# Cross-attention and routed feed-forward on eight cores: value tiles 1 to 5 computed whole in odd slots instead of two thirds in an odd and one third in an even slot

## The chip, the cores and the metric

The program runs on 8 cores of one Trainium2 chip. Each core takes one of the 8 batch elements, with no exchange between cores. The metric is device microseconds of the slowest core, as the median over several executions. Profiles show one execution, core by core; the page is that of the slowest core, here core 4.

## The reference

For each batch element: a layer norm of x (224 x 512), cross-attention with 16 heads of 32 to a context of 750 rows, with an additive bias and a key mask, then a feed-forward layer that picks the two nearest of 32 prototypes and applies their low-rank maps.

```python
q = (query @ w_q.T + b_q).reshape(B, T, H, D)
k = (key @ w_k.T + b_k).reshape(B, S, H, D)
v = (value @ w_v.T + b_v).reshape(B, S, H, D)
scores = jnp.einsum('bthd,bshd->bhts', q * SCALING, k)
scores = scores + attn_bias[None]
scores = jnp.where(key_padding_mask[:, None, None, :], NEG_INF, scores)
attn = jax.nn.softmax(scores, axis=-1)
out = jnp.einsum('bhts,bshd->bthd', attn, v).reshape(B, T, E)
return out @ out_proj_w.T + out_proj_b
...
x = x + _L0_xattn_ref(_layernorm(x, axis=-1), ctx_1024, ctx_1024, ...)
x = x + _L0_ffn_ref(_layernorm(x, axis=-1), L0_ffn_prototypes, L0_ffn_B, ...)
```

## The kernel before

Every engine has one program, written out by hand, and runs it strictly in that order. Waits are semaphores. Matrix products are made in three passes over a high and a low part of each operand.

The middle of the program is a loop of 32 **slots** (`for w in range(UNITS)`, line 1220 on TensorE, 558 on ScalarE, 896 on VectorE). A slot handles one unit: one head and one half of the query rows, 112 x 750 scores. Four heads with one half make a quarter.

- TensorE, in slot w: `turn(w, 0)` and `turn(w, 1)` (line 1092), three transposes each, of the unit's exponentials, into two PSUM banks `prob_ps`; in even slots then `quarter_scores` (line 1070), 12 matmuls that make half of the next quarter's scores; then `value_steps` (line 1020), so many matmuls of the value projection as a table says; then the norms of the prototypes (slot 11) and the weighted sums `weigh` (from slot 11 on).
- ScalarE, in slot w: `exp(w + 1)` (line 460, the instruction is L462), `copy(w)` of the second half of the transposes (line 466, L474), every fourth slot `widen` of the inverse sums (L483), and `values(s)` (line 456, L458), the eviction of value tile s, in the slot in which the table ends that tile.
- VectorE, in slot w: an `add` of scores and bias (L676, with the running minimum), `copy(w)` of the first half of the transposes (L715), a second `add`, and in some slots the finishing of attention outputs, among them `attended_low` (line 734, L738).

`turn(w, 0)` waits for `exp(w)`. `turn(w, j)` also waits until the copies of slot w-1 have emptied its bank. In slots 7 and 9 `turn(w, 1)` begins with the turning of a quarter's inverse sums (L1127), which waits for `widen`. The value projection has 6 tiles of 125 context rows, 12 matmuls each (L1037), that go to PSUM banks `side_ps` and `out_ps`. Tile 0 is made ahead of the loop. `VALUE_CUTS` (line 70) is the table: slot w computes the steps from entry w to entry w+1. The same table puts `values(s)` into the program of ScalarE:

```python
if w + 1 < len(VALUE_CUTS):
    for s in range(ST):
        if VALUE_CUTS[w] < 3 * KT * (s + 1) <= VALUE_CUTS[w + 1]:
            values(s)
```

Beside this GpSimd splits the weights of later stages into high and low parts as their transfers land, and at last the biases of the feed-forward layer (L424, L426). The end of its work hangs on those transfers and not on the slots.

Of the kernel before, what the change touches and what calls it, by code (L numbers as in the profile page):

```python
# [66 lines left out]
K_TILES = 2 * NG  # L67
SHARED_CHUNKS = (1, KT - 1)
QUERY_UNITS = {0: 3}
VALUE_CUTS = (12, 12, 20, 24, 32, 36, 44, 48, 56, 60, 68, 72)  # L70

# [6 lines left out]
def build(nc, x, ctx_t, bias, mask, w_in_t, b_in, w_out_t, b_out, protos_t, fb_t, fa_t, f_bias, temp, out):  # L80
    with ExitStack() as ctx:
# [355 lines left out]
        def _(eng):  # L437
# [18 lines left out]
            def values(s):  # L456
                eng.wait_ge(value_acc_ready, s + 1)
                nc.scalar.activation(v_sb[:, s, :], value_bank[s][0:SW, :], ACT.Copy).then_inc(v_ready, 1)  # L458
# [99 lines left out]
            for w in range(UNITS):  # L558
# [13 lines left out]
                if w == NORMS_UNIT:  # L572
                    eng.wait_ge(p2_ps_ready, 1)
                    nc.scalar.activation(p2[:, :], side_ps[0:TW, 0:NP], ACT.Copy).then_inc(p2_ready, 1)
# [4 lines that stand above are left out]
# [378 lines left out]
        def _(eng):  # L957
# [62 lines left out]
            def value_steps(m0, m1):  # L1020

                for m in range(m0, m1):
                    s, r = divmod(m, 3 * KT)
                    k, (a, c) = r // 3, PASSES[r % 3]
                    if m in (0, 3, 6, 9):
                        eng.wait_ge(wv_ready, m // 3 + 1)
                    if r == 0:

                        if s == 0:
                            eng.wait_ge(q_ready, 1)  # L1030
                        elif s == 1:
                            eng.wait_ge(v_ready, 1)
                        elif s == 2:
                            eng.wait_ge(q_ready, NG)
                        else:
                            eng.wait_ge(v_ready, s - 1)
                    last = nc.tensor.matmul(value_bank[s][0:SW, :], (ctx_hi, ctx_lo)[a][:, k, s * SW:(s + 1) * SW],  # L1037
                                            (w_hi, w_lo)[c][VALUE][:, k, :], start=(r == 0), stop=(r == 3 * KT - 1))
                    if r == 3 * KT - 1:
                        last.then_inc(value_acc_ready, 1)  # L1040
# [29 lines left out]
            def quarter_scores(q, f):  # L1070

                g, c = QUARTERS[q]
                if f:
                    eng.wait_ge(half_added, HG * (q + 1))
                elif q:
                    eng.wait_ge(added, HG * q)
                if q == 0 and f == 0:
                    eng.wait_ge(k_ready, K_TILES)
                if f == 0:
                    eng.wait_ge(q_ready, g + 1)  # L1080
                eng.wait_ge(k_ready, 2 * g + f + 1)
                for n, (a, b) in enumerate(PASSES):
                    for h in range(HG):
                        rows = slice(h * D, (h + 1) * D)
                        last = nc.tensor.matmul(score_bank[h][0:TW, 0:SH[f]],  # L1085
                                                (q_hi, q_lo)[a][rows, g, c * TW:(c + 1) * TW],
                                                (k_hi, k_lo)[b][rows, g, SO[f]:SO[f] + SH[f]],
                                                start=(n == 0), stop=(n == NBLK - 1))
                        if n == NBLK - 1:
                            last.then_inc(scored[h], 1)  # L1090
# [125 lines left out]
            quarter_scores(0, 0)  # L1216
            value_steps(0, VALUE_CUTS[0])
            quarter_scores(0, 1)
            query(2)
            for w in range(UNITS):  # L1220
# [3 lines left out]
                if h % 2 == 0 and q + 1 < NG * TC:  # L1224
                    quarter_scores(q + 1, h // 2)
                if w + 1 < len(VALUE_CUTS):
                    value_steps(VALUE_CUTS[w], VALUE_CUTS[w + 1])
                if w in QUERY_UNITS:
# [83 lines left out]
```

## Time and profile before

| | us |
|---|---|
| median of 3 runs | 127.32 (127.01 to 127.56) |
| profiled execution, its own time | 127.46 |
| span of the slowest core (core 4) in it | 125.7 |
| spans of the eight cores | 124.3 to 125.7 |
| TensorE matmul busy | 117.9 (94%) |
| TensorE weight load busy | 98.1 (78%) |
| VectorE busy | 85.0 (68%) |
| ScalarE busy | 74.6 (59%) |
| GpSimd busy | 49.2 (39%) |

The profiled execution's own time is that of the whole launch on the device; the span runs from the first to the last instruction of a core. Times in rows count from the start of the span. A "slot" is not marked in the trace; it is found by its six transposes of L1100. Where matmuls follow one another the distance between two starts tells more than the length of one, as a matmul's record goes on after the next has begun.

### The profile page before, as it was taken

What the parts mean: (1) busy time and instruction counts of PE and PEld (TensorE: products, weight loads), DVE (VectorE), ACT (ScalarE), POOL (GpSimd) and SP (SyncE); (2) the same over time, 40 slices, a digit from 0 to 9 for tenths busy, and PEclk for the clock granted to TensorE, in tenths of its full rate; (3) what the DMA queues carried; (4) which work ended last, traced back from release to release, by engine and by line L of the source; (5) the groups of instructions that cost most, each with busy time, mean ns of one, the idle gap of its engine ahead of it and who ended that gap; (6) DMA issues with size and microseconds to landing.
All of it is one profiled execution on the core that took longest, in us unless ns stands there. A gap on an engine that the chain in (4) does not pass through costs nothing.

```text
span 125.7 us, 3111 instructions; the slowest of 8 cores (124.3 to 125.7 us)
## 1 busy us (share of the span) xinstructions
PE 117.9 (94%) x1155; PEld 98.1 (78%) x1155; DVE 85.0 (68%) x277; ACT 74.6 (59%) x173; POOL 49.2 (39%) x76
## 2 busy tenths in 40 slices
PE   6959999999989999999999997999998999999990
PEld 6948999996779888788787765877686886886790
DVE  0017872889885767466485888898988665678751
ACT  0735276897096386585867599397887876132300
POOL 3000147369934998089505995000000001676000
PEclk9999999999999999999999999999999999999999
DMA  3999999920197001800081000000000000000022
GB/s 88 203 253 285 288 254 239 291 52 0 33 289 228 3 0 37 297 5 0 0 286 53 0 5 3 5 0 0 5 0 0 0 5 3 10 0 0 0 73 73
DMA packets 7009, 10.57 MB, mean 84 GB/s; under 512 B 1297, under 2 KB 3314, under 8 KB 6994
## 3 DMA queue, kind: packets, MB, share of 16 engines
q1 hardware_dynamic: 6274, 9.22, 26.5%
q10 hardware_dynamic: 720, 1.15, 3.9%
q8 instruction: 9, 0.15, 0.5%
q14 instruction: 6, 0.05, 0.1%
HBM read 9.92 MB, written 0.46 MB: 83 GB/s over the span
## 4 chain that ended last, share of the span: by engine, by line
PE 80%; DMA 6%; issue 5%; DVE 3%; ACT 3%; ACTq 0%; DVEq 0%
PE prob_ps L1100 16%; PE side_ps L1037 10%; PE score_ps L1085 9%; PE out_ps L1117 7%; PE score_ps L1017 6%; DMA ctx_flat<-in_ctx_t 6%; PE out_ps L1037 5%; PE prob_ps L1017 4%; PE score_ps L1142 3%; PE out_ps L1169 2%; PE out_ps L963 2%; PE side_ps L1169 2%; PE score_ps L1194 2%; PE side_ps L1194 2%; ACT scores L462 2%
## 5 line engine op out<-in xcount | busy, mean ns | idle before, releaser
L462 ACT ACTIVATE scores<-scores,neg_max 112x750 f32<-112x750 f32 x32 | 29.3, 917 | 7.6 <-DVE neg_max L676 7.6
L1100 PEld LDWEIGHTS prob_ps<-ident,scores 112*125 112x125 f32 x192 | 25.1, 188 | 6.6 <-issue 3.4
L1100 PE MATMUL prob_ps<-ident,scores 112*125 112x112 f32 x192 | 28.2, 279 | 1.8 <-ACT scores L462 0.9
L676 DVE CUSTOM_DVE_ANT_0 scores<-score_ps,bias_sb,half_max 112x374 f32<-112x374 f32 x32 | 18.2, 603 | 4.2 <-PE score_ps L1085 4.2
L676 DVE CUSTOM_DVE_ANT_0 scores<-score_ps,bias_sb 112x376 f32<-112x376 f32 x32 | 16.4, 544 | 3.5 <-PE score_ps L1085 3.5
L715 DVE COPY probs<-prob_ps 125x336 f32<-125x336 f32 x20 | 10.1, 505 | 7.0 <-PE prob_ps L1100 6.9
L339 POOL TENSOR_SCALAR v<-squares_sum 112x1 f32<-112x1 f32 x2 | 0.4, 192 | 29.9 <-ACT bo_row L594 29.9
L474 ACT ACTIVATE probs<-prob_ps 125x336 f32<-125x336 f32 x20 | 8.9, 445 | 3.4 <-PE prob_ps L1100 3.3
L329 POOL TENSOR_TENSOR w_lo<-w_flat,w_hi 128x512 fp32r<-128x512 f32 x8 | 10.3, 1287 | 0.7
L862 DVE TENSOR_TENSOR ctx_lo<-ctx_flat,ctx_hi 128x750 fp32r<-128x750 f32 x4 | 3.7, 936 | 7.8 <-ACT ctx_hi L512 7.8
L327 POOL TENSOR_SCALAR w_hi<-w_flat 128x512 fp32r<-128x512 f32 x8 | 5.0, 621 | 9.6 <-DMA w_flat<-in_fa_t 6.0
L1017 PE MATMUL score_ps<-ctx_hi,w_first 128*128 128x376 f32 (+1 forms) x32 | 8.5, 337 | 0.0
L1117 PE MATMUL out_ps<-probs,w_flat 125*32 125x112 f32 x240 | 7.8, 263 | 0.0
L715 DVE COPY ctx_flat<-prob_ps 125x336 f32<-125x336 f32 x12 | 6.1, 506 | 1.7 <-PE prob_ps L1100 1.3
L1085 PE MATMUL score_ps<-kh_flat,q_hi 32*112 32x376 f32 (+1 forms) x64 | 6.9, 420 | 0.3 <-DVE neg_max L676 0.3
L384 POOL TENSOR_TENSOR rstd<-veps,minus_half 112x2 f32<-112x2 f32 x1 | 1.9, 1857 | 13.5 <-DVE veps L872 13.5
L1017 PE MATMUL prob_ps<-ctx_hi,w_first 128*128 128x376 f32 (+1 forms) x16 | 5.6, 361 | 1.4 <-ACT ctx_hi L512 1.4
L1117 PEld LDWEIGHTS out_ps<-probs,w_flat 125*32 125x32 f32 x240 | 5.4, 109 | 1.7 <-issue 1.0
L1037 PE MATMUL side_ps<-w_hi,ctx_hi 128*125 128x512 f32 x16 | 6.7, 416 | 0.0
L1037 PE MATMUL side_ps<-w_hi,ctx_lo 128*125 128x512 f32 x16 | 6.6, 413 | 0.0
L980 PE MATMUL prob_ps<-ones 128*112 128x112 f32 x30 | 5.6, 372 | 1.1 <-DVE ones L639 1.1
L474 ACT ACTIVATE ctx_flat<-prob_ps 125x336 f32<-125x336 f32 x12 | 5.3, 445 | 2.0 <-PE prob_ps L1100 1.8
(220 smaller groups left out, 299.8 us busy)
## 6 DMA issues: line engine op xcount, KB each, us to landing
w_flat<-in_w_in_t SPq DMA_DIRECT2D x8, 256.0 KB, 12.9
w_flat<-in_w_in_t SPq DMA_DIRECT2D x2, 512.0 KB, 14.0
w_flat<-in_w_out_t SPq DMA_DIRECT2D x1, 1024.0 KB, 7.8
w_flat<-in_fb_t SPq DMA_DIRECT2D x1, 1024.0 KB, 6.2
w_flat<-in_fa_t SPq DMA_DIRECT2D x1, 1024.0 KB, 5.8
x_in<-in_x SPq DMA_DIRECT2D x2, 448.0 KB, 8.9
bias_sb<-in_bias SPq DMA_DIRECT2D x2, 328.1 KB, 14.1
ctx_flat<-in_ctx_t ACTq DMA_DIRECT2D x3, 188.0 KB, 6.2
```

Source lines behind the costliest of these rows:

```text
L329: eng.tensor_tensor(dst_lo, src, dst_hi.bitcast(F32), ALU.subtract).then_inc(done, 1)
L462: nc.scalar.activation(scores[:, w % NSC, :], scores[:, w % NSC, :], ACT.Exp, bias=neg_max[:, w:w + 1], scale=-1.0, accum_out=sums[:, w:w ...
L474: nc.scalar.activation(probs_sb[q % NPB][:, h * ST + BT:(h + 1) * ST, :], prob_ps[1][0:SW, 0:BT * TW].rearrange("p (s t) -> p s t", s=BT), ...
L676: nc.vector.tensor_tensor_reduce(out=scores[:, w % NSC, cols], in0=score_bank[h][0:TW, 0:SH[f]], in1=bias_sb[:, QUARTERS[q][1], cols], sca ...
L715: nc.vector.tensor_copy(probs_sb[q % NPB][:, h * ST:h * ST + BT, :], prob_ps[0][0:SW, 0:BT * TW].rearrange("p (s t) -> p s t", s=BT))\
L980: nc.tensor.matmul(x_bank[1][0:TW, 0:TW], ones[:, :], ones[:, :], start=True, stop=True)
L1017: return nc.tensor.matmul(key_bank[j][:, 0:SH[f]], (w_hi, w_lo)[a][KEY][:, k, g * P:(g + 1) * P], (ctx_hi, ctx_lo)[c][:, k, SO[f]:SO[f] + ...
L1037: last = nc.tensor.matmul(value_bank[s][0:SW, :], (ctx_hi, ctx_lo)[a][:, k, s * SW:(s + 1) * SW], (w_hi, w_lo)[c][VALUE][:, k, :], start=( ...
L1085: last = nc.tensor.matmul(score_bank[h][0:TW, 0:SH[f]], (q_hi, q_lo)[a][rows, g, c * TW:(c + 1) * TW], (k_hi, k_lo)[b][rows, g, SO[f]:SO[f ...
L1100: last = nc.tensor.transpose(prob_ps[j][0:SW, s * TW:(s + 1) * TW], scores[:, w % NSC, (BT * j + s) * SW:(BT * j + s + 1) * SW], ident[0:T ...
L1117: last = nc.tensor.matmul(out_ps[h * D:(h + 1) * D, c * TW:(c + 1) * TW], v_sb[:, s, (g * HG + h) * D:(g * HG + h + 1) * D], probs_sb[q % ...
L1169: last = nc.tensor.matmul(h_ps[c][0:TW, :], yt_part[a][:, k, c * TW:(c + 1) * TW], (w_hi, w_lo)[d][FB][:, k, :], start=(k == 0 and (a, d) ...
```

## The change

One table is changed. Before, odd slots 1 to 9 computed 8 steps of a value tile and even slots 2 to 10 the last 4. Now odd slots compute all 12, and even slots none.

```diff
-VALUE_CUTS = (12, 12, 20, 24, 32, 36, 44, 48, 56, 60, 68, 72)
+VALUE_CUTS = (12, 12, 24, 24, 36, 36, 48, 48, 60, 60, 72)
```

On TensorE, from the last of the eight steps of slot 1 to the start of slot 3's values, before (L1100 are the transposes of a slot, L1085 the scores of the next quarter, L1037 the value steps):

```order
L1037 MATMUL side_ps<-w_lo,ctx_hi 125x512
L1100 MATMUL prob_ps<-ident,scores 125x112 x6
L1085 MATMUL score_ps<-kh_flat,q_hi 112x374 x4
L1085 MATMUL score_ps<-kl_flat,q_hi 112x374 x4
L1085 MATMUL score_ps<-kh_flat,q_lo 112x374 x4
L1037 MATMUL side_ps<-w_hi,ctx_lo 125x512
L1037 MATMUL side_ps<-w_hi,ctx_hi 125x512
L1037 MATMUL side_ps<-w_lo,ctx_hi 125x512
L1037 MATMUL side_ps<-w_hi,ctx_lo 125x512
L1100 MATMUL prob_ps<-ident,scores 125x112 x6
L1037 MATMUL out_ps<-w_hi,ctx_hi 125x512
```

The same place now:

```order
L1037 MATMUL side_ps<-w_lo,ctx_hi 125x512
L1037 MATMUL side_ps<-w_hi,ctx_lo 125x512
L1100 MATMUL prob_ps<-ident,scores 125x112 x6
L1085 MATMUL score_ps<-kh_flat,q_hi 112x374 x4
L1085 MATMUL score_ps<-kl_flat,q_hi 112x374 x4
L1085 MATMUL score_ps<-kh_flat,q_lo 112x374 x4
L1100 MATMUL prob_ps<-ident,scores 125x112 x6
L1037 MATMUL out_ps<-w_hi,ctx_hi 125x512
```

The four steps that stood between the scores of slot 2 and the transposes of slot 3 stand ahead of the transposes of slot 2; the same happens in slots 4, 6, 8 and 10.

On ScalarE, slots 1 and 2 and the start of slot 3, before (L462 is `exp`, here of units 2, 3 and 4; L474 is `copy`; L458 is `values`):

```order
L462 ACTIVATE scores,sums<-scores,neg_max 112x750
L474 ACTIVATE ctx_flat<-prob_ps 125x336
L462 ACTIVATE scores,sums<-scores,neg_max 112x750
L474 ACTIVATE ctx_flat<-prob_ps 125x336
L458 ACTIVATE w_flat<-side_ps 125x512
L462 ACTIVATE scores,sums<-scores,neg_max 112x750
```

And now:

```order
L462 ACTIVATE scores,sums<-scores,neg_max 112x750
L474 ACTIVATE ctx_flat<-prob_ps 125x336
L458 ACTIVATE w_flat<-side_ps 125x512
L462 ACTIVATE scores,sums<-scores,neg_max 112x750
L474 ACTIVATE ctx_flat<-prob_ps 125x336
L462 ACTIVATE scores,sums<-scores,neg_max 112x750
```

The eviction of the value tile has moved ahead of `exp(3)` and `copy(2)`, one slot earlier. The order on VectorE and GpSimd, and that of SyncE's transfers, is what it was.

## Rows read from the trace of the kernel before

**Rows 1.** The waits of TensorE alone, 36 to 66 us: total, times, longest.

```profile
PE prob_ps L1100 <- ACT scores L462: 0.3, 1, 0.3
```

**Rows 2.** Busy time by stretch, two of the five pairs of slots.

```profile
39.36:44.32 4.96, 4.96 (x39) 4.06 (x38) 3.92 (x13) 3.04 (x8) 4.71 (x6) 1.00 0.19 43
...
59.45:64.72 5.27, 5.22 (x40) 4.12 (x38) 3.27 (x11) 3.52 (x10) 1.97 (x3) 1.00 0.27 75
```

**Rows 3.** Timeline of TensorE, slots 2 and 3: start, length, then the group.

```profile
41.30 0.81 PE L1100 MATMUL prob_ps<-ident,scores 112*125 112x112 f32 x6
42.03 0.43 PE L1085 MATMUL score_ps<-kh_flat,q_hi 32*112 32x374 f32 x4
...
42.73 0.50 PE L1037 MATMUL side_ps<-w_hi,ctx_lo 128*125 128x512 f32 x1
43.06 0.39 PE L1037 MATMUL side_ps<-w_hi,ctx_hi 128*125 128x512 f32 x1
43.29 0.39 PE L1037 MATMUL side_ps<-w_lo,ctx_hi 128*125 128x512 f32 x1
43.52 0.39 PE L1037 MATMUL side_ps<-w_hi,ctx_lo 128*125 128x512 f32 x1
43.75 0.81 PE L1100 MATMUL prob_ps<-ident,scores 112*125 112x112 f32 x6
```

**Rows 4.** Timeline of ScalarE, end of slot 2 and start of slot 3.

```profile
43.95 0.60 ACT L458 ACTIVATE w_flat<-side_ps 125x512 f32<-125x512 f32 x1 [1.35 <-PE side_ps L1037]
44.44 0.92 ACT L462 ACTIVATE scores<-scores,neg_max 112x750 f32<-112x750 f32 x1
...
45.34 0.44 ACT L474 ACTIVATE ctx_flat<-prob_ps 125x336 f32<-125x336 f32 x1
```

**Rows 5.** Timeline, slot 16, whose transposes wait for their exponentials (ScalarE, TensorE).

```profile
72.52 0.92 ACT L462 ACTIVATE scores<-scores,neg_max 112x750 f32<-112x750 f32 x1 [1.00 <-DVE neg_max L676]
73.58 1.07 PE L1100 MATMUL prob_ps<-ident,scores 112*125 112x112 f32 x6 [0.21 <-ACT scores L462]
```

**Rows 6.** Timeline of TensorE: three transposes behind values (slot 7), behind scores (slot 15).

```profile
53.70 0.48 PE L1100 MATMUL prob_ps<-ident,scores 112*125 112x112 f32 x3
54.02 0.26 PE L1127 MATMUL prob_ps<-ident,rsum_wide 112*128 112x112 f32 x1
...
71.66 0.58 PE L1100 MATMUL prob_ps<-ident,scores 112*125 112x112 f32 x3
72.08 0.26 PE L1127 MATMUL prob_ps<-ident,rsum_wide 112*128 112x112 f32 x1
```

**Rows 7.** Timeline of ScalarE: copy and widening, slot 8.

```profile
57.16 0.45 ACT L474 ACTIVATE probs<-prob_ps 125x336 f32<-125x336 f32 x1 [0.36 <-PE prob_ps L1100]
57.51 0.30 ACT L483 ACTIVATE rsum_wide<-rsum 112x128 f32<-112x128 f32 x1
```

**Rows 8.** Timeline of TensorE's weight loads: the prototype norms, slot 11.

```profile
64.72 0.27 PEld L1067 LDWEIGHTS side_ps<-pt_sq,ones 128*112 128x112 f32 x2 [0.22 <-ACT w_flat L458]
```

**Rows 9.** Timelines of GpSimd, VectorE and TensorE, slots 16 to 18, and L738 again later.

```profile
75.97 1.26 POOL L426 TENSOR_TENSOR ctx_hi<-w_flat,ctx_hi 32x512 fp32r<-32x512 f32 x1
...
76.33 1.15 DVE L738 SCALAR_TENSOR_TENSOR xt_lo<-attn,bias_col,xt_hi 128x224 fp32r<-128x224 f32 x1
...
78.52 0.88 PE L1100 MATMUL prob_ps<-ident,scores 112*125 112x112 f32 x6 [0.80 <-DVE probs L715]
...
87.79 0.45 DVE L738 SCALAR_TENSOR_TENSOR xt_lo<-attn,bias_col,xt_hi 128x224 fp32r<-128x224 f32 x1
```

**Rows 10.** Spans of cores; timelines of core 6, VectorE and TensorE, slots 16 and 18.

```profile
core 0: 124.5 us, clock 1.000
core 6: 125.2 us, clock 1.000
...
76.46 0.64 DVE L738 SCALAR_TENSOR_TENSOR xt_lo<-attn,bias_col,xt_hi 128x224 fp32r<-128x224 f32 x1
78.13 0.88 PE L1100 MATMUL prob_ps<-ident,scores 112*125 112x112 f32 x6 [0.29 <-DVE probs L715]
```

## The prediction

> **What bounds the kernel now.** I read the busy shares first, then the waits of TensorE in the stage that the change touches, then the timelines of TensorE and ScalarE slot by slot, then the same rows on other cores. TensorE is busy 94% of the span. In slots 1 to 10 it is busy from end to end: from 36 to 66 us it waits once, for 0.3 us, ahead of slot 0 [rows 1], and a pair of slots (an odd one with 8 value steps, an even one with 4) takes 4.96 us, all of it busy, while ScalarE works 3.04 and VectorE 3.92 us [rows 2]. The granted clock there is 1.00, the 2.4 GHz level. So any wait that the change opens on TensorE in this stage goes into the time, one for one, unless something later gives it back.
>
> Work per pair stays what it was. What matters is who feeds the transposes of the odd slot. ScalarE runs in program order, and the eviction of a finished value tile now stands ahead of the exponential that the next odd slot transposes.
>
> **The handoff, part by part.** Let s be the start of a tile's last value step.
>
> *ScalarE.* The eviction starts 0.43 us after s (43.52 to 43.95), the exponential behind it 0.49 later (43.95 to 44.44) [rows 3, 4]. Transposes that wait for an exponential start 1.06 us after its start (72.52 to 73.58) [rows 5]. Sum: the odd slot's transposes can start at s + 1.98.
>
> *TensorE.* Before, that was no limit: the exponential behind the eviction belonged to the next even slot, with eight value steps between. Now TensorE has only this to do: transposes of the even slot start at s + 0.23 (43.52 to 43.75), its scores 0.73 later (41.30 to 42.03), and what follows the scores 0.70 after them (42.03 to 42.73) [rows 3]. It is through at s + 1.66.
>
> *The new wait* is 1.98 - 1.66 = **0.32 us**, in front of slots 3, 5, 7, 9 and 11: 5 x 0.32 = +1.6. Behind the waiting transposes stand the twelve steps of the next tile, so the next eviction is late by as much, and the waits add up instead of merging. No trace shows this wait yet. From below I bound it by 0.2 (each of the three handoffs 0.04 shorter). From above: the exponential is followed by the even slot's copy, 0.90 us after the exponential's start and 0.44 long (45.34 against 44.44) [rows 4], and the second half of the odd slot's transposes needs that copy. It ends at s + 0.92 + 0.90 + 0.44 = s + 2.26, ahead of s + 1.98 + 0.42 = s + 2.40, where these three would start [rows 6], so it should cost nothing; if it does cost the 0.16 by which slot 16 is longer, the wait is nearer 0.5. I take 0.32, since its three parts are this same handoff.
>
> *Switches between shapes.* The first value step behind scores takes 0.33 us instead of 0.23 (42.73 to 43.06, then 43.06 to 43.29) [rows 3]; five of these go: -0.5. Three transposes behind scores take 0.42 us (71.66 to 72.08), behind values 0.32 (53.70 to 54.02) [rows 6]; five of these come: +0.5. Together nothing.
>
> *The inverse sums.* In slot 9 the second transposes begin with sums that `widen` must have written. It starts 0.35 us after the copy and takes 0.30 [rows 7], so it ends at s + 1.82 + 0.35 + 0.30 = s + 2.47 against s + 2.40: +0.1 with the handoff. Slot 7's sums were widened in slot 4, long before.
>
> *The end of the stage.* In slot 11 the prototype norms waited 0.22 us for the last eviction [rows 8]. That eviction now ends ahead of slot 11: -0.2.
>
> *VectorE* keeps its order. Its adds for the next scores fall into the odd slot, which is longer than before, and it has over a microsecond free in each pair [rows 2], so I cost it at nothing; if it were late, the scores of the even slot would wait and push the wait of 0.32 further out.
>
> Slot 12 on core 4 is so reached 1.6 + 0.1 - 0.2 = **1.5 us** later.
>
> **What is given back.** On core 4 `attended_low` in slot 16 takes 1.15 us where the same instruction later takes 0.45, and it lies under GpSimd's last tensor operation (75.97 to 77.23). The transposes of slot 18 then wait 0.80 us for VectorE [rows 9]. GpSimd's work hangs on transfers, not on slots, and stays where it is; VectorE's instruction comes 1.5 us later, at 77.8, when GpSimd is done. It then takes 0.45, and 1.15 - 0.45 = **0.7 us** of that wait goes. Core 6 has the same in small: 0.64 us, a wait of 0.29 [rows 10], so about 0.2 to win. Cores with spans like core 0's have none of it.
>
> **The sum.** Core 4: 125.7 + 1.5 - 0.7 = 126.5. Core 6: 125.2 + 1.5 - 0.2 = 126.5. Core 0: 124.5 + 1.5 = 126.0 [rows 10]. The slowest core is at 126.5, that is 0.8 more than before. The profiled execution took 127.46 us with a span of 125.7, so 1.76 lies around the span: 126.5 + 1.76 = 128.3. It was 0.14 above the median of the runs, 127.32; I leave that, since the part that differs among runs is likely the collision that goes. Against the median 128.3 is +0.8%.
>
> **A rule against this sum.** The trace shows tiles going to two banks in turn, with ScalarE idle 1.35 us before an eviction [rows 4], so there is slack to hide one. The Trainium skill, Perfetto Trace Analysis, section Matmuls, says that independent matmul groups should rotate through PSUM banks, so that the evacuation of one runs under the next group's matmuls. By that the eviction would cost nothing, and the sum would hold no wait. I go by the rows: the bank is free in time, but the exponential in the queue behind the eviction is not.
>
> **The rivals.**
> 1. *No wait appears* (the evictions hide, by the rule above). For it: ScalarE is busy only 3.04 of 4.96 us in a pair. Against it: the chain of 1.98 against 1.66, each link seen. It decides if the three links together shrink by 0.32 us. Then only the 0.2 of the norms is won and the collision stays: 127.46 - 0.2 = 127.3. If moreover transposes behind scores cost nothing extra, 0.5 more goes: 126.7, about 0.5% under the median, and this is the side on which the kernel would be faster. Chance 0.10, half of it faster.
> 2. *The wait is half as long* (0.16). The shift is then 0.7, `attended_low` starts at 77.0 and still meets 0.2 us of GpSimd's operation, so 0.5 is won: 127.46 + 0.7 - 0.5 = 127.7, no change that can be told. Chance 0.14.
> 3. *Nothing is given back*: a GpSimd operation still lies under VectorE's instruction on the slowest core, or a core that starts later without a collision sets the time, or the copy of rows 4 costs its 0.16 in each pair. For it: the collision differs by core, 1.15 us against 0.64 [rows 9, 10], so GpSimd's end does not sit at the same place everywhere. 127.46 + 1.5 = 129.0. Chance 0.14.
>
> That the change does not do what it says is no rival: the order of instructions shows all five tiles moved.
>
> **How the numbers follow.** Forecast 128.3, chance 0.62, with its own range 127.8 to 128.8 from waits of 0.2 to 0.4. A measurement of this kernel can tell about 0.5%, 0.64 us, from no change, so 126.68 to 127.96 counts as the same. Slower: the forecast but for its lower edge, 0.57, and rival 3, 0.14: 0.71. Faster: half of rival 1, 0.05. The same: what is left, 0.24. The range reaches from rival 1 without its extra gain, 127.3, to rival 3 with a little of the longer wait, 129.1.
>
> **What would show it.** Right: in the changed profile TensorE waits for ScalarE's exponentials five times, about 0.3 us each, in front of slots 3, 5, 7, 9 and 11; ScalarE's L458 is followed at once by L462; the norms do not wait for L458; L738 in slot 16 takes 0.45 on core 4. Wrong: no such waits, or waits with VectorE as releaser, or a wait of slot 18 for VectorE as long as before.

## The result and the profile after

The changed kernel takes 128.68 us (median of 13 runs, 127.79 to 129.8), the kernel before 127.45 in the same comparison (13 runs, 126.8 to 128.09). The ratio is 1.0112, 95% interval 1.008 to 1.0144: slower by 1.1%. The profiled execution spans 126.9 us on its slowest core, core 3.

TensorE's waits in the changed stretch, 36 to 70 us, core 3 of the changed kernel (total, times, longest), against the single wait of [rows 1]:

```profile
PE prob_ps L1100 <- ACT scores L462: 1.5, 6, 0.3
```

One of the six is the old one in front of slot 0. The other five stand in front of slots 3, 5, 7, 9 and 11. Slot 2 and the start of slot 3 on TensorE, core 3 (timeline; it answers to [rows 3]):

```profile
42.47 0.40 PE L1037 MATMUL side_ps<-w_hi,ctx_lo 128*125 128x512 f32 x1
42.70 0.81 PE L1100 MATMUL prob_ps<-ident,scores 112*125 112x112 f32 x6
43.44 0.43 PE L1085 MATMUL score_ps<-kh_flat,q_hi 32*112 32x374 f32 x4
...
44.45 0.92 PE L1100 MATMUL prob_ps<-ident,scores 112*125 112x112 f32 x6 [0.24 <-ACT scores L462]
45.14 0.47 PE L1037 MATMUL out_ps<-w_hi,ctx_hi 128*125 128x512 f32 x1
```

The same moment on ScalarE (timeline; it answers to [rows 4]):

```profile
42.91 0.60 ACT L458 ACTIVATE w_flat<-side_ps 125x512 f32<-125x512 f32 x1 [1.76 <-PE side_ps L1037]
43.40 0.91 ACT L462 ACTIVATE scores<-scores,neg_max 112x750 f32<-112x750 f32 x1
44.21 0.19 ACT L462 ACTIVATION_READ_ACCUMULATOR scores<-scores,neg_max 112x1 f32 x1
44.30 0.44 ACT L474 ACTIVATE ctx_flat<-prob_ps 125x336 f32<-125x336 f32 x1
```

Read the two together. The last value step starts at 42.47. The eviction L458 waits for it until 42.91, the exponential L462 follows at 43.40, and the transposes of slot 3 start at 44.45, which is 1.98 us after the last value step. TensorE had its scores out at 43.44 + 0.70 = 44.14. So the wait is 0.31 us from start to start. The view says 0.24, because it counts idle time only from the end of the last record.

The slots with inverse sums and the prototype norms, core 3 (timelines of TensorE, slots 7, 9 and 11, and of ScalarE, the widening for slot 9):

```profile
55.05 0.58 PE L1100 MATMUL prob_ps<-ident,scores 112*125 112x112 f32 x3 [0.24 <-ACT scores L462]
55.47 0.26 PE L1127 MATMUL prob_ps<-ident,rsum_wide 112*128 112x112 f32 x1
...
60.41 0.58 PE L1100 MATMUL prob_ps<-ident,scores 112*125 112x112 f32 x3 [0.24 <-ACT scores L462]
60.59 0.30 ACT L483 ACTIVATE rsum_wide<-rsum 112x128 f32<-112x128 f32 x1
61.04 0.29 PE L1127 MATMUL prob_ps<-ident,rsum_wide 112*128 112x112 f32 x1
...
66.04 0.92 PE L1100 MATMUL prob_ps<-ident,scores 112*125 112x112 f32 x6 [0.23 <-ACT scores L462]
66.80 0.29 PE L1067 MATMUL side_ps<-pt_sq,ones 128*112 128x32 f32 x2
```

In slot 9 the sums come 0.63 us after the first transposes, in slot 7 only 0.42: 0.21 us of waiting for `widen`, whose record ends at 60.59 + 0.30 = 60.89. In slot 11 the norms follow the transposes after 0.76 us, against 0.85 before (63.87 to 64.72 on core 4), without a wait for the eviction.

VectorE's L738 of slot 16 and GpSimd's last tensor operation, core 3 (timelines; they answer to [rows 9]):

```profile
78.33 0.45 DVE L738 SCALAR_TENSOR_TENSOR xt_lo<-attn,bias_col,xt_hi 128x224 fp32r<-128x224 f32 x1
...
74.58 1.27 POOL L426 TENSOR_TENSOR ctx_hi<-w_flat,ctx_hi 32x512 fp32r<-32x512 f32 x1
```

GpSimd is done at 75.85, well ahead. L738 takes 0.45 us on all eight cores, and slot 18 waits for VectorE on none. Before, three cores had a long one: 0.64 us on core 6, 0.77 on core 2, 1.15 on core 4. What L738 takes over 0.45 us goes into the time of its core one for one: from slot 16 to slot 18 it is 4.22 or 4.23 us wherever L738 is short, and 4.42, 4.55 and 4.93 on these three.

Where the time went shows best in pieces. The first is the distance from the start of slot 0's transposes to that of slot 16's; it holds the whole stage that the change touches, and the profiles of one kernel agree in it within 0.1 us on all cores.

| slowest core of the profile | before, core 4 | after, core 3 |
|---|---|---|
| slot 0 starts | 35.80 | 36.27 |
| slot 16 starts | 73.58 | 75.59 |
| slot 0 to slot 16 | 37.78 | 39.32 |
| slot 16 to the end of the span | 52.1 | 51.3 |
| span | 125.7 | 126.9 |

The stage costs 1.54 us more, the rest 0.8 less, and the slowest core of this execution began 0.47 us later: +1.2 us. The change touches nothing ahead of slot 0, so that last term is not its doing. The cores of this one profile start slot 0 between 34.02 and 36.27 us, those of the profile before between 35.13 and 35.90; what sets these starts was not looked into.

### The profile page after: what moved, and what is told of

Same layout as the page of the kernel before. It is cut to its first block, busy times and chain, and to the rows that moved or that the text cites. A ratio compares the mean times of both kernels' runs of the same rounds, so it can differ in the third digit from the quotient of the medians.

```text
span 126.9 us, 3111 instructions; the slowest of 8 cores (124.8 to 126.9 us)
## 1 busy us (share of the span) xinstructions
PE 119.4 (94%) x1155; PEld 99.5 (78%) x1155; DVE 83.9 (66%) x277; ACT 74.3 (59%) x173; POOL 49.1 (39%) x76
## 3 DMA queue, kind: packets, MB, share of 16 engines
q10 hardware_dynamic: 720, 1.15, 3.2%
## 4 chain that ended last, share of the span: by engine, by line
PE 79%; ACT 9%; issue 4%; DMA 4%; DVE 2%; DVEq 0%; ACTq 0%
PE prob_ps L1100 15%; PE side_ps L1037 9%; PE out_ps L1117 8%; PE score_ps L1017 7%; PE score_ps L1085 6%; ACT scores L462 5%; PE out_ps L1037 4%; DMA w_flat<-in_w_in_t 4%; PE prob_ps L1017 4%; PE score_ps L1142 3%; ACT w_flat L458 2%; PE out_ps L963 2%; PE side_ps L1169 2%; PE out_ps L1169 2%; PE score_ps L1194 2%
## 5 line engine op out<-in xcount | busy, mean ns | idle before, releaser
L462 ACT ACTIVATE scores<-scores,neg_max 112x750 f32<-112x750 f32 x32 | 29.3, 916 | 8.3 <-DVE neg_max L676 8.3
L1100 PEld LDWEIGHTS prob_ps<-ident,scores 112*125 112x125 f32 x192 | 24.8, 188 | 8.3 <-ACT scores L462 4.7
L1100 PE MATMUL prob_ps<-ident,scores 112*125 112x112 f32 x192 | 28.8, 282 | 2.2 <-ACT scores L462 2.1
L329 POOL TENSOR_TENSOR w_lo<-w_flat,w_hi 128x512 fp32r<-128x512 f32 x8 | 10.3, 1283 | 0.7
L474 ACT ACTIVATE probs<-prob_ps 125x336 f32<-125x336 f32 x20 | 8.8, 442 | 1.1 <-PE prob_ps L1100 1.1
L1017 PE MATMUL score_ps<-ctx_hi,w_first 128*128 128x376 f32 (+1 forms) x32 | 9.0, 353 | 0.0
L1085 PE MATMUL score_ps<-kh_flat,q_hi 32*112 32x376 f32 (+1 forms) x64 | 6.9, 420 | 0.3 <-DVE neg_max L676 0.3
L980 PE MATMUL prob_ps<-ones 128*112 128x112 f32 x30 | 6.1, 398 | 1.1 <-DVE ones L639 1.1
L980 PEld LDWEIGHTS prob_ps<-ones 128*112 128x112 f32 x30 | 5.9, 306 | 1.1 <-DVE ones L639 1.1
L394 POOL TENSOR_TENSOR w_lo<-w_flat,w_hi 128x512 fp32r<-128x512 f32 x4 | 5.1, 1291 | 4.2 <-ACT w_hi L531 4.2
L1037 PE MATMUL side_ps<-w_hi,ctx_hi 128*125 128x512 f32 x16 | 6.7, 416 | 0.0
```

What stands on the lines that cost most here:

```text
L329: eng.tensor_tensor(dst_lo, src, dst_hi.bitcast(F32), ALU.subtract).then_inc(done, 1)
L394: eng.tensor_tensor(w_lo[VALUE][:, k, :], w_raw[VALUE][:, k, :], w_hi[VALUE][:, k, :].bitcast(F32), ALU.subtract).then_inc(wv_ready, 1)
L462: nc.scalar.activation(scores[:, w % NSC, :], scores[:, w % NSC, :], ACT.Exp, bias=neg_max[:, w:w + 1], scale=-1.0, accum_out=sums[:, w:w ...
L474: nc.scalar.activation(probs_sb[q % NPB][:, h * ST + BT:(h + 1) * ST, :], prob_ps[1][0:SW, 0:BT * TW].rearrange("p (s t) -> p s t", s=BT), ...
L980: nc.tensor.matmul(x_bank[1][0:TW, 0:TW], ones[:, :], ones[:, :], start=True, stop=True)
L1017: return nc.tensor.matmul(key_bank[j][:, 0:SH[f]], (w_hi, w_lo)[a][KEY][:, k, g * P:(g + 1) * P], (ctx_hi, ctx_lo)[c][:, k, SO[f]:SO[f] + ...
```

## The experiments

The kernel before was run beside every experiment on the same chip. Beside e1 to e4 it took 128.42 us, beside e5 and e6 128.58, beside e7 to e9 127.83, so ratios to it are read, not microseconds. The distance from slot 0 to slot 16, given below as the mean of the eight cores, can be compared directly: the granted clock in it is 1.00 on every core of every profile here, the 2.4 GHz level. None of these kernels leaves work out; the last group and one before it add work into a spare buffer.

**Evict one slot later** (e1). TensorE keeps the changed order; on ScalarE the eviction stands behind the exponential again, ahead of the even slot's copy:

```diff
                 exp(w + 1)
...
+                if 0 < w < len(VALUE_CUTS):
+                    for s in range(ST):
+                        if VALUE_CUTS[w - 1] < 3 * KT * (s + 1) <= VALUE_CUTS[w]:
+                            values(s)
                 copy(w)
...
-                if w + 1 < len(VALUE_CUTS):
-                    for s in range(ST):
-                        if VALUE_CUTS[w] < 3 * KT * (s + 1) <= VALUE_CUTS[w + 1]:
-                            values(s)
```

> The changed kernel with one thing undone: the eviction of a value tile runs one slot later on ScalarE, behind the exponential that the next odd slot transposes and ahead of that slot's copy; TensorE's order stays that of the change. Theory (the eviction ahead of the exponential makes the wait): the five waits for ScalarE in front of slots 3, 5, 7, 9 and 11 go; the 1.6 us of the change are won back, and the 0.2 us that slot 11 waited for the last eviction before the change stay away, so 127.2, 0.2 under the kernel before. Rival (the even slot without value steps is too short for the copies or for VectorE, wherever the eviction stands): waits of the same length with another releaser, the time stays near 128.7.

Measured: ratio 0.9984 to the kernel before (0.9956 to 1.0012). From slot 0 to slot 16 it takes 37.50 us, 1.83 less than the changed kernel and 0.3 less than the one before. Slots 10 and 11 on TensorE, core 5 (timeline):

```profile
64.19 0.40 PE L1037 MATMUL side_ps<-w_hi,ctx_lo 128*125 128x512 f32 x1
64.42 0.81 PE L1100 MATMUL prob_ps<-ident,scores 112*125 112x112 f32 x6
65.16 0.43 PE L1085 MATMUL score_ps<-kh_flat,q_hi 32*112 32x374 f32 x4
...
65.86 0.91 PE L1100 MATMUL prob_ps<-ident,scores 112*125 112x112 f32 x6
66.61 0.29 PE L1067 MATMUL side_ps<-pt_sq,ones 128*112 128x32 f32 x2
```

The same twelve steps in a row, the same short even slot, and the odd slot's transposes start 0.70 us behind the scores without any wait, at 1.67 us after the last step: the 1.66 of the sum. The rival, that the short even slot itself is the trouble, is out. The expected 127.2 us was meant against a kernel before of 127.4; that is a ratio of 0.998. Its trace shows one thing that the expectation left out: with the stage short again, the collision is back. L738 takes 0.53, 0.68 and 1.00 us on cores 0, 3 and 6.

**Eleven steps and one** (e5, against the kernel before). Nearly all the work moves, the eviction does not:

```diff
-VALUE_CUTS = (12, 12, 20, 24, 32, 36, 44, 48, 56, 60, 68, 72)
+VALUE_CUTS = (12, 12, 23, 24, 35, 36, 47, 48, 59, 60, 71, 72)
```

> The kernel before with cuts at 11 and 1: odd slots compute 11 steps of a value tile, even slots one, so that nearly all the work moves as in the change, but the eviction stays in the even slot's program on ScalarE, behind the exponential. Theory (the place of the eviction decides, not the steps): no wait of the transposes for ScalarE, slot 11 waits 0.2 us for the last eviction as before, the time that of the kernel before, 127.4 plus or minus 0.4. Rival (long odd and short even slots cost by themselves): 11 of 12 of the change's loss, so about 128.6.

Measured: ratio 0.9995 (0.997 to 1.0021), and 37.81 us from slot 0 to slot 16, as before. Slot 2 and the norms of slot 11, core 4 (timelines of TensorE and of its weight loads):

```profile
42.93 0.50 PE L1037 MATMUL side_ps<-w_hi,ctx_lo 128*125 128x512 f32 x1
43.27 0.80 PE L1100 MATMUL prob_ps<-ident,scores 112*125 112x112 f32 x6
43.84 0.48 PE L1037 MATMUL out_ps<-w_hi,ctx_hi 128*125 128x512 f32 x1
...
64.26 0.27 PEld L1067 LDWEIGHTS side_ps<-pt_sq,ones 128*112 128x112 f32 x2 [0.22 <-ACT w_flat L458]
```

A single value step left in the even slot keeps the exponential ahead of the eviction, and the longer odd slots cost nothing; the 0.22 us of slot 11 is there again.

**Evict twice** (e6). The changed kernel, with a second eviction of tiles 1 to 5 into a spare buffer ahead of the real one:

```diff
                 eng.wait_ge(value_acc_ready, s + 1)
+                if s:
+                    eng.wait_ge(v_ready, s)
+                    nc.scalar.activation(spare[0:SW, :], value_bank[s][0:SW, :], ACT.Copy)
                 nc.scalar.activation(v_sb[:, s, :], value_bank[s][0:SW, :], ACT.Copy).then_inc(v_ready, 1)
```

> The changed kernel, in which ScalarE evicts each of value tiles 1 to 5 twice, first into a spare buffer. Theory (eviction and exponential in a chain of 0.43, 0.49 and 1.06 us set the start of the odd slot): each of the five waits grows by the 0.49 us of one more eviction, from 0.31 to 0.80, in sum 2.5 us more than the changed kernel, 131.1. Rival (the wait is set by something beside the eviction, such as the copies): clearly less than 2 us more.

Measured: ratio 1.0311 (1.0282 to 1.034), 2.0 points above the changed kernel, and 41.77 us from slot 0 to slot 16, 2.44 more. Slot 3, core 1 (timelines of ScalarE and TensorE; L466 is the exponential here):

```profile
43.40 0.60 ACT L461 ACTIVATE spare<-side_ps 125x512 f32<-125x512 f32 x1 [1.76 <-PE side_ps L1041]
43.89 0.59 ACT L462 ACTIVATE w_flat<-side_ps 125x512 f32<-125x512 f32 x1
44.37 0.92 ACT L466 ACTIVATE scores<-scores,neg_max 112x750 f32<-112x750 f32 x1
...
45.44 0.92 PE L1104 MATMUL prob_ps<-ident,scores 112*125 112x112 f32 x6 [0.73 <-ACT scores L466]
```

The wait grows from 0.24 to 0.73 in the view, by one eviction; five of these are 2.44 us. The chain scales as a chain should, and waits add up.

**The give-back, by moving GpSimd's bias instructions early** (e2 on the kernel before, e3 on the changed one, e4 on e1). The two instructions on the biases run ahead of the last weight split:

```diff
             split_fb()
+            eng.wait_ge(value_acc_ready, ST)
+            eng.wait_ge(fbias_loaded, 16 * NBLK)
+            eng.tensor_scalar(fb_st, fbias[:, :], ...).then_inc(fb_ready, 1)
...
+            eng.wait_ge(fb_ready, 2)
             split_fa()
```

> The kernel before, with GpSimd's two instructions on the feed-forward biases moved ahead of the last weight split, into time in which GpSimd waits for a transfer. Theory (VectorE's finishing of the first attention output is blocked while GpSimd's last tensor operation runs): that instruction takes 0.45 us on all cores, slot 18 waits for VectorE on none, and executions whose slowest core paid up to 0.7 us get shorter: 0.2 to 0.4 us off the median, 127.1. Rival (the long instruction of that one execution had another cause): still over 0.6 us on some cores, and no change of the time.

> The changed kernel with the same move of GpSimd's bias instructions. Theory (the change has already carried VectorE's instruction out of the collision): nothing more to win, 128.7, and against the kernel before with the same move the whole 1.5 us of the waits show. Rival (the collision still costs on some cores in some executions after the change): 0.2 us or more under the changed kernel, 128.4 or less.

> The changed order on TensorE with the eviction behind the exponential, and the bias instructions of GpSimd early. Theory: no wait for ScalarE in slots 3 to 11, no collision, no wait for the last eviction in slot 11: 0.2 under the kernel before with the early biases, so 126.9, and the fastest of all. Rival (the place of the eviction is not the cause): 128.5.

Measured, all against the kernel before: e2 0.9976 (0.9945 to 1.0007), e3 1.0124 (1.0082 to 1.0166), e4 0.994 (0.9912 to 0.9969). So e3 wins nothing over the change, as expected, and it stands 1.5 points, some 1.9 us, above e2: with hardly a collision on either side the whole of the stage's 1.5 us shows, as far as the intervals tell. e2 has the expected direction, but its interval takes in no change, and the expectation for its trace held on seven cores only. On core 2 a late weight split took the place of the biases (timelines of GpSimd, VectorE, TensorE; L740 is L738 of the other kernels):

```profile
76.23 1.28 POOL L329 TENSOR_TENSOR w_lo<-w_flat,w_hi 128x512 fp32r<-128x512 f32 x1
...
77.10 0.65 DVE L740 SCALAR_TENSOR_TENSOR xt_lo<-attn,bias_col,xt_hi 128x224 fp32r<-128x224 f32 x1
...
78.78 0.88 PE L1102 MATMUL prob_ps<-ident,scores 112*125 112x112 f32 x6 [0.30 <-DVE probs L717]
```

So it is not the biases alone that collide. GpSimd waited 2.82 us for the transfer of these weights, until 69.68, and then worked without a pause to 77.51: its work ends when a transfer lets it end. In e4 the instruction took 0.45 us on all eight cores, and e4 is the only kernel here that is clearly faster than the one before, by 0.6%. It differs from e1 only in the early biases and has no collision on any core, and stands 0.44 points below e1, though the two intervals still touch. The spans say the same: over the 12 executions of each the fastest core averages 124.2 us in both, the slowest 126.4 in e1 and 126.0 in e4.

**GpSimd kept at work late** (e7, e8), with the change itself again beside them (e9). Behind GpSimd's last instruction on the changed kernel, four reading operations, or twelve that only write:

```diff
             eng.wait_ge(fb_ready, 2)
+            for n in range(4):
+                eng.tensor_tensor(spare[:, :], w_hi[FA][:, 0, :].bitcast(F32), w_lo[FA][:, 0, :].bitcast(F32), ALU.add)\
+                   .then_inc(spare_step, 1)
+                eng.wait_ge(spare_step, n + 1)
```

```diff
+            for n in range(12):
+                eng.memset(spare[:, :], 0.0).then_inc(spare_step, 1)
+                eng.wait_ge(spare_step, n + 1)
```

> The changed kernel with four more tensor operations of GpSimd (two inputs from SBUF, some 1.3 us each, into a spare buffer) behind its last one, so that it is still at work when VectorE finishes the first attention output in slot 16. Theory (VectorE's instruction, which has two inputs in SBUF, is blocked by a GpSimd operation that reads there, and slot 18 then waits): on most cores the instruction takes over 0.45 us, up to 1.7, the wait for VectorE in front of slot 18 comes back, and the time is 0.4 to 0.8 us above the changed kernel of the same call; that is what the change gives back on a core that collided. Rival (the long instruction has nothing to do with GpSimd, or its delay is hidden): 0.45 us, and no change of the time.

> The same with twelve GpSimd instructions that only write (they fill the spare buffer) in place of the four that read. Theory (only what GpSimd reads gets in the way): VectorE's instruction stays at 0.45 us, the time that of the changed kernel. Rival (any GpSimd work on SBUF blocks it): as long as with the reads.

> The changed kernel itself, to be compared on the same chip as the two above. Theory: 1.0112 of the kernel before, within its interval of 1.008 to 1.0144; VectorE's instruction at 0.45 us on all or nearly all cores.

Measured: e7 1.0145 (1.0089 to 1.0201), e8 1.011 (1.0075 to 1.0145), e9 1.0099 (1.0063 to 1.0135). In e9 L738 took 0.45 us on all eight cores. With reads, VectorE's instruction took 0.75 to 1.43 us on seven cores and 0.45 on one, core 7, where it began 0.09 us before such an operation ended. Core 3 of e7 (timelines of GpSimd, VectorE, TensorE; L744 is L738):

```profile
76.45 1.27 POOL L432 TENSOR_TENSOR spare<-w_hi,w_lo 128x512 f32<-128x512 f32 x1
...
76.54 1.43 DVE L744 SCALAR_TENSOR_TENSOR xt_lo<-attn,bias_col,xt_hi 128x224 fp32r<-128x224 f32 x1
...
79.01 0.88 PE L1106 MATMUL prob_ps<-ident,scores 112*125 112x112 f32 x6 [1.08 <-DVE probs L721]
```

And core 1 of e8 (timelines; L743 is L738):

```profile
76.48 5.77 POOL L432 MEMSET spare<- 128x512 f32 x10
...
77.60 0.45 DVE L743 SCALAR_TENSOR_TENSOR xt_lo<-attn,bias_col,xt_hi 128x224 fp32r<-128x224 f32 x1
```

Under a reading operation VectorE's instruction ends 0.25 us after GpSimd's (76.45 + 1.27 = 77.72, against 76.54 + 1.43 = 77.97), just as in the kernel before (75.97 + 1.26 = 77.23, against 76.33 + 1.15 = 77.48) [rows 9]. Under writes it is not slowed on any core. So the mechanism of the give-back is shown in the traces, and its worth on a core too: in e7 slots 16 to 18 take 4.53 to 5.21 us on the seven cores and 4.22 on the eighth, each longer by what L738 takes over 0.45. Its worth in the time of the slowest core is not settled: e7 stands 0.5 points above e9, in the expected direction, but their intervals overlap widely.

## Why the prediction was right, and where it was off

- **TensorE has no slack in slots 1 to 10, so a new wait goes into the time.** Right: 5 waits of 0.31 us, and with the smaller terms below some 1.53 us more from slot 0 to slot 16 on every core.
- **The handoff of 0.43, 0.49 and 1.06 us.** Right to 0.01: 42.47 to 42.91 to 43.40 to 44.45. e1 (order on ScalarE undone, order on TensorE kept) takes the whole of it away, e5 (steps moved, eviction not) never has it, and e6 adds one eviction to each. Rival 1, no wait, and rival 2, half a wait, are out.
- **The even slot's copy costs nothing.** Right: behind the waiting transposes the next values start 0.69 us later (44.45 to 45.14); in e1, behind scores and without a wait, it is 0.68.
- **Switches between shapes cancel.** Right: e1 has the new order on TensorE without the waits, and from slot 3 to slot 11, where as many switches of either kind are won as lost, it takes 20.12 us against 20.13 before.
- **The inverse sums, +0.1.** The step is right and was mis-sized: 0.21 us in slot 9. `widen` ended when the prediction said, 2.46 us after the last value step (58.43 to 60.89; forecast 2.47), but TensorE took it up only 0.15 us later, at 61.04, where the forecast +0.1 left about 0.03 for that.
- **The norms, -0.2.** The step is right, no wait in slot 11, and was a little small: e1, without the other waits, takes 0.3 us less than the kernel before from slot 0 to slot 16. That the stage's 1.5 us still came out is in part luck, as this term and the one above were off by 0.1 us each in opposite directions.
- **The give-back, -0.7.** This is the step that was mis-sized. On the core that collided it happened as said: 52.1 us from slot 16 to the end became 51.3, and L738 fell from 1.15 to 0.45. But I took the 0.7 us of one execution for the difference of medians. Taking the collision out of the kernel before (e2) was worth 0.24% of its time, some 0.3 us, with an interval that includes zero, and from e1 to e4 0.44 points went. The slowest core is not always one that collides: in the profiles of e1 and e2 it is one that starts late (slot 0 at 37.88 and 37.77 us) and has L738 at 0.45. Nor is the collision the main part that differs among runs, as the prediction supposed: e4, without one in its profile, still goes from 127.18 to 128.48. In the profile after, that core (core 3) began slot 0 at 36.27, ahead of which nothing was changed. That is one of the ways of rival 3, so the time, 128.68, lies between the forecast, 128.3, and rival 3, 129.0. The stage costs 1.53 us; 1.23 us of it, the difference of the medians, reached the time.

The rule that the prediction weighed, of the Trainium skill, Perfetto Trace Analysis, section Matmuls, that rotating PSUM banks puts one group's evacuation under the next group's matmuls, does not decide here. The trace agrees with it as far as the banks go: between 36 and 70 us on core 3 no value step (L1037) has a wait for another engine. The price is paid one step further, by what is queued behind the evacuation on ScalarE.

What stays open: how much of the collision's 0.7 us is in the median of the kernel before. e2 bounds it between nothing and 0.55% of the time, and e2 still had a collision on one core.

## What to carry to other kernels

An engine that runs in program order must have its urgent instruction ahead of the one that waits. Moving work on the bound engine by a table can also move, through the same table, an instruction on another engine in front of the one that the bound engine needs next; look at the other engine's order first. And a gain that one execution shows on its slowest core can be worth less in the median, as another core is close behind: 0.7 us on core 4 here, some 0.3 in the median.

## What was not expected of the hardware

The prediction read the collision from two rows [rows 9] and did not ask what kind of GpSimd operation makes it. It matters sharply. With GpSimd reading two inputs, VectorE's instruction with two inputs in SBUF took up to 1.43 us instead of 0.45, and ended 0.25 us behind GpSimd's; with GpSimd writing without pause it took 0.45 on all eight cores. The Trainium skill, SBUF — State Buffer, section Who interferes with whom, states that a VectorE instruction with two SBUF inputs contends with a GpSimd instruction that reads SBUF and not with one that only writes it, and calls the port pair that the two share an exclusive lock. The traces of e7 and e8 agree: 0.75 to 1.43 us on seven cores under reads, 0.45 on all eight under writes.
